# Edge attention of a graph layer in batches of four groups of 256 edges

**Profiler page.** How to read it: one execution, slowest core, us unless ns; L and a number is a source line. 1 busy time by engine, 2 the same in 40 slices (tenths; PEclk the granted TensorE clock), 3 DMA queues, 4 the chain that set the end, 5 groups by cost and what they waited for, 6 DMA issues and landing times.

```text
span 3396.9 us, 41056 instructions
## 1 busy us (share of the span) xinstructions
PE 2132.6 (63%) x8676; PEld 1622.2 (48%) x8676; DVE 1636.3 (48%) x4650; ACT 851.2 (25%) x2223; POOL 1988.4 (59%) x2008
## 2 busy tenths in 40 slices
PE   0577766455544554399738777787765743888860
PEld 0355444233333333277525466666654433777750
DVE  7543443455667534400164367777765855000007
ACT  0222211000000002022124456565554120222210
POOL 0577777677777777777545477777765200111125
PEclk9988888676676665599968989989999855999985
DMA  4010000444444521223110144333389111555543
GB/s 106 16 24 2 1 1 2 128 129 127 126 127 131 90 25 44 66 83 122 56 33 17 34 105 102 103 103 103 102 84 77 11 38 37 161 165 169 168 121 96
DMA packets 161702, 274.73 MB, mean 81 GB/s; under 512 B 65017, under 2 KB 96730, under 8 KB 160503
## 3 DMA queue, kind: packets, MB, share of 16 engines
q0 software_dynamic: 86080, 152.04, 21.8%
q1 hardware_dynamic: 59444, 107.48, 9.9%
q10 hardware_dynamic: 16128, 14.69, 1.3%
HBM read 240.59 MB, written 33.38 MB: 81 GB/s over the span
## 4 chain that ended last, share of the span: by engine, by line
PE 30%; POOL 22%; DVE 14%; issue 14%; DVEq 9%; DMA 8%; ACT 2%; POOLq 1%; ACTq 1%; SPq 0%; PEldq 0%
POOL slot L703 15%; PE bank L1124 9%; PE bank L1134 8%; DMA SCR<-tab,gi 6%; PE bank L790 6%; POOL SCR L765 4%; POOL SCR L1219 2%; DVE SCR L1495 2%; DVEq L1501 2%; DVE WD L1566 2%; DVE SCR L1537 1%; PE bank L1347 1%; DVEq L660 1%; PE bank L1352 1%; POOLq L222 1%
## 5 line engine op out<-in xcount | busy, mean ns | idle before, releaser
L765 POOL DMA_INDIRECT SCR<-tab,gi x960 | 937.5, 977 | 350.3 <-issue 256.3
L703 POOL DMA_INDIRECT slot<-rec,place x782 | 784.5, 1003 | 338.0 <-issue 237.4
L790 PE MATMUL bank<-SCR 128*125 128x256 f32 x896 | 302.2, 499 | 307.4 <-DVE SCR L772 209.9
L790 PEld LDWEIGHTS bank<-SCR 128*125 128x125 f32 x896 | 214.0, 250 | 394.7 <-DVE SCR L772 246.2
L1193 DVE TENSOR_TENSOR xnT<-bank,xnT 128x256 f32<-128x256 f32 x112 | 47.5, 424 | 622.5 <-PE bank L1134 622.5
L1095 POOL DMA_INDIRECT xnT<-hrow,idxX x112 | 107.7, 961 | 406.2 <-PE bank L1113 297.5
L1124 PE MATMUL bank<-xnT,SCR 128*128 128x256 f32 (+1 forms) x896 | 310.5, 509 | 45.9 <-ACT xnT L1157 36.7
L1124 PEld LDWEIGHTS bank<-xnT,SCR 128*128 128x128 f32 x896 | 250.9, 324 | 99.8 <-issue 57.2
L1592 PE MATMUL bank<-SCR,WD 128*125 128x256 f32 x1024 | 265.9, 404 | 24.7 <-ACT WD L1580 23.9
L1134 PE MATMUL bank<-SCR 128*128 128x256 f32 x1152 | 261.0, 383 | 18.5 <-ACT SCR L1164 18.5
L1134 PEld LDWEIGHTS bank<-SCR 128*128 128x128 f32 x1152 | 215.0, 190 | 59.0 <-ACT SCR L1164 23.2
(11 more groups left out here) (272 smaller groups left out, 3594.0 us busy)
## 6 DMA issues: line engine op xcount, KB each, us to landing
SCR<-in_L_ffn_w SPq DMA_DIRECT2D x80, 512.0 KB
SCR<-in_L_ffn_w SPq DMA_DIRECT2D x16, 1024.0 KB
SCR<-tab,gi POOLq DMA_INDIRECT x960, 2.8
ys<-xnT ACTq DMA_DIRECT2D x112, 128.0 KB, 2.5
slot<-rec,place POOLq DMA_INDIRECT x782
XN<-in_edge_attr SPq DMA_DIRECT2D x48, 256.0 KB, 3.2
hrow<-SCR SPq DMA_DIRECT2D x10, 625.0 KB
xnT<-in_L_ffn_b SPq DMA_DIRECT2D x48, 128.0 KB
```

The source lines that it names most:

```text
L703: p.indirect_dma_start(table, bass.IndirectOffsetOnAxis(ap=place[0:lanes, c:c + 1], axis=0), rec[0:lanes, c, :], None).then_inc(S(f"sent{q ...
L765: p.indirect_dma_start(dst[:, u, :], None, table, bass.IndirectOffsetOnAxis(ap=gi[:, u:u + 1], axis=0)).then_inc(S(f"e_g{w}"), 16)
L790: t.matmul(psum[2 + w % 4][0:R, 0:D], s0[:, u, :], g0[:, u, :], start=(k == 0), stop=(k == GT0 - 1)).then_inc(S("e0_sum"), 1)
```

**Old kernel.**

| what | before |
|---|---|
| time, median of 3 runs | 3390.41 us (3389.38 to 3393.69) |
| time of the profiled execution | 3398.72 us |
| span of its trace | 3396.9 us |
| TensorE (PE) busy | 2132.6 us, 63% of the span |
| VectorE (DVE) busy | 1636.3 us, 48% |
| ScalarE (ACT) busy | 851.2 us, 25% |
| GpSimd (POOL) busy | 1988.4 us, 59% |
| edge stage: first gather to last summing matmul | 1944.6 us to 2670.4 us |
| a stretch of that stage, 2060 to 2300 us: busy | PE 192.01, DVE 190.17, ACT 144.32, POOL 182.78 us |
| granted TensorE clock in that stretch | 0.94 of full speed |

**Computes.**

```python
z = h @ W_func.T
concat_z = jnp.concatenate([z[edge_src], z[edge_dst], w], axis=-1)
e = leaky_relu(concat_z @ W_att.T, negative_slope=0.01)[:, 0]
m = segment_max(e, edge_dst, num_segments=N)
e_exp = jnp.exp(e - m[edge_dst])
denom = segment_sum(e_exp, edge_dst, num_segments=N)
alpha = e_exp / denom[edge_dst]
agg = segment_sum(alpha[:, None] * z[edge_src], edge_dst, num_segments=N)
```

**Change tried.** The groups of this stage shrink from four tiles to two (256 edges), and their number is rounded up to whole batches of eight tiles: 440 tiles, 220 groups, 55 batches of four groups. All loops of the stage are unrolled. The gathers take their row numbers straight from `slots_`, into a ring of four batches. The mask is one compare on VectorE over eight tiles, one ScalarE pass for each tile that subtracts a large number where the destination differs and adds the score, and one transposition on TensorE. The maximum of four groups is taken together: two reductions of two groups each, then operations on four columns, with the running maximum as a scan that starts anew where the block changes (`blk_new`). The destinations' own scores for every group, `dG`, come from one matmul at the end of the stage before. The denominator is summed as one more column of the row, by the matmul that sums the rows.

```diff
-GT0, GT1 = 2, 4
+GT0, GT1 = 2, 2
 EU = 16
-EU1 = 32
+TB = 8
+RING1 = 4
...
-G1 = -(-slots(E, NT, GT1) * GT1 // EU1) * EU1 // GT1
+G1 = -(-slots(E, NT, GT1) * GT1 // TB) * TB // GT1
...
+        def v_block_changes(v):
+            v.tensor_scalar(blk_is[:, :], gbF[0:NT, 0:G1], lane[0:NT, 0:1], None, ALU.is_equal)
+            v.memset(blk_new[:, 0:1], 0.0)
+            v.tensor_tensor(blk_new[:, 1:G1], gbF[0:R, 1:G1], gbF[0:R, 0:G1 - 1], ALU.not_equal)
+            v.drain()
+            v.tensor_scalar(blk_new[:, 1:G1], blk_new[:, 1:G1], FAR, None, ALU.mult)
+            v.drain()
...
+            t.wait_ge(S("a1_zr"), done(NT // U5 - 1, U5 - 1))
+            t.transpose(psum[0][0:NT, 0:R], dcol[:, :], ident[0:R, 0:R]).then_inc(S("a1_dt"), 1)
+            t.wait_ge(S("a1_dT"), 1)
+            t.matmul(psum[1][0:R, 0:G1], dT[0:NT, :], blk_is[:, :], start=True, stop=True).then_inc(S("a1_dg"), 1)
...
-                    a.copy(zrow[:, u, :], psum[2 + 4 * (u % 2)][0:R, 0:ROW1]).then_inc(S("a1_zr"), 1)
+                    a.copy(zrow[:, u, 0:D + 1], psum[2 + 4 * (u % 2)][0:R, 0:D + 1])
+                    a.copy(dcol[:, ds(i * U5 + u, 1)], psum[2 + 4 * (u % 2)][0:R, D + 1:D + 2]
+                           ).then_inc(S("a1_zr"), 1)
...
+        NB1, GB = T1 // TB, TB // GT1
...
+        def scores(b, pair):
+            return psum[2 * (b % 2) + pair][0:R, :]
+        def p_edges1(p):
+            for t in range(T1):
+                b = t // TB
+                if t % TB == 0 and b >= RING1:
+                    p.wait_ge(S("e1_sum"), GB * (b - RING1 + 1))
+                    p.sem_inc(S("holds_waits"), 1)
+                p.indirect_dma_start(g1[:, t % (RING1 * TB), :], None, tab1,
+                                     bass.IndirectOffsetOnAxis(ap=slots_[:, t, 1:2].bitcast(I32), axis=0)
+                                     ).then_inc(S(f"e1_in{b % RING1}"), 16)
+        def v1_far(v, b):
+            if b >= 2:
+                v.wait_ge(S("e1_x"), TB * (b - 1))
+            v.tensor_tensor(far[:, b % 2, :].rearrange("p (k r) -> p k r", k=TB),
+                            iota[:, 1:R + 1].unsqueeze(1).broadcast_to([128, TB, R]),
+                            slots_[:, b * TB:(b + 1) * TB, 0].unsqueeze(2).broadcast_to([128, TB, R]), ALU.not_equal)
+        def v1_scores(v, b):
+            first = b % RING1 * TB
+            v.wait_ge(S(f"e1_in{b % RING1}"), 16 * TB * (b // RING1 + 1))
+            v.tensor_tensor(gs[:, b % 2, :], g1[:, first:first + TB, D], slots_[:, b * TB:(b + 1) * TB, 2], ALU.add
+                            ).then_inc(S("e1_gs"), 1)
+        def v1_max(v, b):
+            for pair in range(2):
+                v.wait_ge(S("e1_dt"), 2 * b + pair + 1)
+                v.tensor_reduce(gmx[:, b % 2, 2 * pair:2 * pair + 2],
+                                scores(b, pair).rearrange("p (w e) -> p w e", w=2), AX_X, ALU.max)
+            v.drain()
+            g, q = slice(b * GB, (b + 1) * GB), b % 2
+            after = slice(b * GB + 1, (b + 1) * GB + 1)
+            v.tensor_tensor(gmx[:, q, :], gmx[:, q, :], dG[:, g], ALU.add)
+            v.drain()
+            v.scalar_tensor_tensor(lk[:, q, :], gmx[:, q, :], 0.01, gmx[:, q, :], ALU.mult, ALU.max)
+            v.drain()
+            v.tensor_tensor_scan(mrun[:, after], blk_new[:, g], lk[:, q, :], mrun[:, b * GB:b * GB + 1],
+                                 ALU.add, ALU.max)
+            v.drain()
+            v.tensor_tensor(fall[:, q, :], mrun[:, g], blk_new[:, g], ALU.add)
+            v.tensor_tensor(bsA[:, q, :], dG[:, g], mrun[:, after], ALU.subtract)
+            v.scalar_tensor_tensor(bsB[:, q, :], dG[:, g], 0.01, mrun[:, after], ALU.mult, ALU.subtract)
+            v.drain()
+            v.tensor_tensor(fall[:, q, :], fall[:, q, :], mrun[:, after], ALU.subtract).then_inc(S("e1_max"), 1)
+        def v1_prob(v, b):
+            for pair in range(2):
+                j = 2 * b + pair
+                v.wait_ge(S("e1_exp"), j + 1)
+                v.tensor_tensor(E1[:, j % 2, :], E1[:, j % 2, :], E2[:, j % 2, :], ALU.max).then_inc(S("e1_p"), 1)
+        def v1_acc(v, b, blocks):
+            for w in range(GB):
+                g = b * GB + w
+                v.drain()
+                v.wait_ge(S("e1_sum"), g + 1)
+                a = turn(AGGW[:, ds(blocks[w], 1), :])
+                v.scalar_tensor_tensor(a, a, rsc[:, b % 2, w:w + 1], psum[6 + g % 2][0:R, 0:ROW1], ALU.mult, ALU.add
+                                       ).then_inc(S("e1_acc"), 1)
         def v_e1(v):
-            seed(v, "e1_p", "e1_acc", n=GU)
-            v.tensor_scalar(nkey[:, :], slots_[:, :, 0], -BIG, None, ALU.mult)
-            v.drain().then_inc(S("e1_nkey"), 1)
-            settled = (EVERY, v1_settled)
-            skewed(v, (-2, v1_scores), (0, v1_max), settled, (0, v1_leaky), (-2, v1_onehot), settled,
-                   (0, v1_new), (1, v1_prob), settled, (0, v1_shift), (3, v1_acc), settled, (0, v1_keep))
+            v.wait_ge(S("a1_dg"), 1)
+            v.tensor_copy(dG[:, :], psum[1][0:R, 0:G1])
+            v.memset(mrun[:, 0:1], FAR)
+            v1_far(v, 0)
+            for b in range(NB1 + 1):
+                if b < NB1:
+                    v1_scores(v, b)
+                if b >= 1:
+                    if (b - 1) % 2 == 0:
+                        n = min(2, NB1 - (b - 1))
+                        loaded = load_blocks(gblk1, (b - 1) * GB, n * GB)
+                    v1_acc(v, b - 1, loaded[(b - 1) % 2 * GB:][:GB])
+                if b < NB1:
+                    v1_max(v, b)
+                    if b + 1 < NB1:
+                        v1_far(v, b + 1)
+                    v1_prob(v, b)
         def a_e1(a):
-            seed(a, "e1_exp", "e1_ps", n=GU)
-            for w in range(GU):
-                a_rows(a, "e1", 0, w)
-            a.wait_ge(S("e1_nkey"), 1)
-            skewed(a, (-2, a1_far), (0, a1_exp), (1, a1_turned), (2, a1_rows))
+            for b in range(NB1):
+                q = b % 2
+                a.wait_ge(S("e1_gs"), b + 1)
+                if b >= 2:
+                    a.wait_ge(S("e1_dt"), 2 * (b - 1))
+                for k in range(TB):
+                    a.activation(xe[:, q, k, :], far[:, q, k * R:(k + 1) * R], ACT.Identity,
+                                 bias=gs[:, q, k:k + 1], scale=-BIG).then_inc(S("e1_x"), 1)
+                a.wait_ge(S("e1_max"), b + 1)
+                a.activation(rsc[:, q, :], fall[:, q, :], ACT.Exp)
+                for pair in range(2):
+                    j = 2 * b + pair
+                    if j >= 2:
+                        a.wait_ge(S("e1_pt"), j - 1)
+                    for w in range(2):
+                        at = slice(w * GS, (w + 1) * GS)
+                        u = 2 * pair + w
+                        a.activation(E1[:, j % 2, at], scores(b, pair)[:, at], ACT.Exp, bias=bsA[:, q, u:u + 1])
+                        k = a.activation(E2[:, j % 2, at], scores(b, pair)[:, at], ACT.Exp, bias=bsB[:, q, u:u + 1],
+                                         scale=0.01)
+                    k.then_inc(S("e1_exp"), 1)
+                for pair in range(2):
+                    j = 2 * b + pair
+                    a.wait_ge(S("e1_pt"), j + 1)
+                    if j >= 2:
+                        a.wait_ge(S("e1_sum"), 2 * (j - 1))
+                    a.copy(Ps[:, j % 2, :, :], psum[4 + j % 2][:, :].rearrange("p (k r) -> p k r", k=2 * GT1)[:, :, 0:R]
+                           ).then_inc(S("e1_ps"), 1)
         def t_e1(t):
-            seed(t, "e1_dt", "e1_pt", n=GU)
-            t.sem_inc(S("e1_sum"), GT1 * GU)
-            skewed(t, (-1, t1_mask), (2, t1_sum), (1, t1_turn))
+            for b in range(NB1):
+                for pair in range(2):
+                    if b >= 2:
+                        t.wait_ge(S("e1_exp"), 2 * (b - 2) + pair + 1)
+                    for k in range(2 * GT1):
+                        u = pair * 2 * GT1 + k
+                        t.wait_ge(S("e1_x"), b * TB + u + 1)
+                        j = t.transpose(scores(b, pair)[:, k * 128:(k + 1) * 128], xe[:, b % 2, u, :], ident[:, :])
+                    j.then_inc(S("e1_dt"), 1)
+                for pair in range(2):
+                    j = 2 * b + pair
+                    t.wait_ge(S("e1_p"), j + 1)
+                    if j >= 2:
+                        t.wait_ge(S("e1_ps"), j - 1)
+                    for k in range(2 * GT1):
+                        m = t.transpose(psum[4 + j % 2][:, k * 128:k * 128 + R], E1[:, j % 2, k * 128:(k + 1) * 128],
+                                        ident[0:R, 0:R])
+                    m.then_inc(S("e1_pt"), 1)
+                for pair in range(2):
+                    j = 2 * b + pair
+                    t.wait_ge(S("e1_ps"), j + 1)
+                    for w in range(2):
+                        g = 2 * j + w
+                        if g >= 2:
+                            t.wait_ge(S("e1_acc"), g - 1)
+                        for k in range(GT1):
```

(111 more changed lines are left out.)

**Effect.** Change in run time: +1.6%.

| what | before | after |
|---|---|---|
| time, median | 3392.05 us | 3445.88 us (3443.92 to 3448.27) |
| ratio after / before | | 1.0156, 95% interval 1.0140 to 1.0172 |
| span of the trace | 3396.9 us | 3442.1 us |
| edge stage: first gather | 1944.6 us | 1938.9 us |
| edge stage: last summing matmul | 2670.4 us | 2713.2 us |

The kernel became 1.6% slower. All of it is in the stage that the change touches: it starts 5.7 us earlier, takes 48.5 us more, and what comes behind it takes 2.4 us more (728.9 against 726.5 us), together the 45.2 us between the two spans.

A forecast was written before the change was run, and what follows sets the result against it. The serial chain of a batch was taken to bound the edge stage: 12.7 us from the rows, about 14 us with the clock, stage 770 us, some 10 us start and tail, kernel 54 us later at 3445 us; range 3350 to 3530 us.

The forecast's parts named there:

- the lost overlap costs more than the smaller padding saves: Edge attention of layer 1: engines wait for each other within a batch, about 14 us each; kernel 54 us later.
- the gathers keep off the end: Edge stage, GpSimd: 440 unrolled gathers at 1.24 us need about 546 us; a ring of four batches keeps them from limiting.
- the clock: TensorE in each batch of the edge stage: slower work after pauses, put at half a microsecond a batch.
- The rest: One edge-stage batch without the clock's half microsecond: the rows sum to 12.7 us, the batch with clock to about 14.
- some sums run slower: TensorE's sums after pauses of several us; four matmuls earlier took 1.72 us after a pause, 0.87 us later.
- The eight sums: TensorE's summing of one batch of eight tiles: 8 x 0.52 = 4.16 us on the chain.
- The price of 0.52 us a tile: TensorE's sums in the edge stage: time taken for each tile, giving 4.16 us for eight.
- The mask transpositions: TensorE in each edge-stage batch: 1.33 us for eight tiles, 0.17 us a tile, counted on the chain.
- The small operations: Each edge-stage batch: about ten small operations with drains, 1.6 us on the chain.
- the exponentials: ScalarE in each edge-stage batch: nine exponentials, 3.6 us, with 256 columns estimated at 0.42 us each.
- The start and the tail: Beginning and end of the edge stage, outside its 55 batches: some 10 us.
- The way to the other side: Edge stage: clock holds, small operations shorter; batch 12 us, stage 660, kernel 3335; chance of faster by over 0.2%: 0.27.

The follow-up runs named there:

- experiment 5: The changed kernel with twelve extra matmuls after every batch's mask transpositions and two more between its two turnings back, results unused: 3334.44 us, ratio 0.9832.

**Why the prediction was right, and where its terms were not.**

**The main cause.** The change puts the engines of the edge stage one behind the other: in each of 55 batches TensorE sums, then VectorE finds the maximum, then ScalarE takes the exponentials, and only then TensorE goes on. TensorE therefore pauses about 4.8 us in every batch, the granted clock falls to 0.50 before it goes on (in the batch above it was 1.00 up to 2312.40 us and 0.50 from 2312.80 us), and the next turning back and the first half of the sums run at that clock (1.10 instead of 0.65 us, and 1.72 instead of about 0.9 us for each of two groups). With matmuls of no use put into the pauses, and nothing else changed, the clock stayed at 0.99, a batch fell from 13.5 to 11.47 us and the kernel from 3446 to 3334 us, below the 3393 us of the kernel before beside it. So the slow clock turned a gain of 1.7% into a loss of 1.6%. The order is what lies behind it: with the same instructions, but the next batch's masks and maximum put ahead of this batch's sums, the kernel took 3281 us, its gathers following each other every 1.29 us; in that order the granted clock was 0.90 as well.

The granted clock was 0.75 in the middle of the stage (2100 to 2600 us) with the pauses, and 0.99 with matmuls in them.

**The step that held.** The prediction was that the lost overlap costs more than the smaller padding saves, with a batch of about 14 us, a stage of 770 us and a kernel of 3445 us. Measured were 13.53 us, 774.3 us and 3445.9 us. Its statement that the gathers keep off the end held too: with nine batches of padding added a batch cost 13.3 us, where its eight gathers need 10.0 us (1.25 us each).

**The terms that were mis-sized.** That the total came so close is luck: two errors of opposite sign cancelled, the clock 1.6 us a batch too low and the rest 2.0 us too high.

- The clock was put at half a microsecond in a batch; it costs 13.53 - 11.47 = 2.06 us. The prediction let "some sums run slower", but in every batch the sums of two of the four groups and the turning back do.
- The rest was put at 13.5 us, the batch of about 14 us without the clock, and is 11.47 us. The rows give 12.7 us of it; the other 0.8 us is a term that no run shows. The handoffs between engines took 0.02 to 0.13 us each with the pauses filled (experiment 5), about 0.2 us a batch in all. The eight sums take 3.65 us on the chain at a granted clock of 0.99 and not 4.16. The price of 0.52 us a tile was the busy time before, counted for every group of four tiles to the end of its last matmul: most groups took 1.99 us, 0.50 us a tile, while the 16 matmuls of a batch follow each other every 0.23 us; slower groups, of up to 3.46 us, are the rest. The mask transpositions (1.33 us) hardly lie on the path: they run while VectorE still accumulates, and the chain goes by that accumulation (0.48 us) and two reductions (1.20) instead of transpositions and one reduction (2.02). The small operations took 1.4 and not 1.6 us, and the exponentials 3.1 and not 3.6 (those over 256 columns follow each other every 0.36 to 0.37 us on the chain, where the author's estimate was 0.42).
- The start and the tail were put at some 10 us; 774.3 - 55 x 13.53 leaves 30 us, 9.8 of them in the one batch that an addition on GpSimd lengthens (last section).

**The way to the other side.** The prediction named it as a clock that holds and shorter small operations: a batch of 12 us, a stage of 660 us, a kernel of 3335 us. That is nearly the kernel with the filled pauses (11.47, 661.8 and 3334 us). What decided the sign was thus the clock, to which the sum had given the smallest of its terms.

**What the parts are worth.** With the tile count of before (512 instead of 440) the changed kernel took 5.1% more than the kernel before, so the smaller padding is worth about 120 us to it. Groups of 256 edges alone, with the order, the mask and the turns of eight groups as before, made the kernel 4.9% slower: a group of two tiles took 3.87 us on average where 3.4 us were expected: seven of eight take about 3.6 us, the eighth, at the turn of the loop, 5.65 us. Per eight tiles that is 15.5 us against 13.5 us in the change, so what the change does beside making the groups smaller is together a gain. About 1 us of these 2 us is the turn of the loop, which is gone with the unrolling; how much the batches of four, the mask, the scan and the denominator's column bring each was not tried.

**What to carry to other kernels.**

When a change makes stages run one after another, add the chain of one round, and price the first part of TensorE's work at half the clock, as it was granted here (0.50), if each round leaves it idle as here (4.84 us); the chain and the clock belong together, since TensorE's pause slowed its own work after it. Read the clock from the intervals at which its consumer takes results (1.72 then 0.9 us here), not only from the mean. The remedy is to reorder so that the next round's first half fills the pause (3281 us); matmuls of no use in the pause show the cause, and bring a part of it (3334 us).

**What was not expected of the hardware.**

Pauses much shorter than 4.8 us still cost clock: with nine extra matmuls in the long pause of each batch the longest pauses left on TensorE were 1.4 and 0.8 us in most batches and 1.8 us in some, the granted clock over the stage's middle was 0.91, and the stage gained 57.5 us (716.8 us) of the 112.5 that filling all pauses gave.

An addition over a large tile on GpSimd, near the end of the stage, held up VectorE. Timeline of the changed kernel:

```profile
2660.60 13.68 POOL L1838 TENSOR_TENSOR X<-X,g2b 125x6400 f32<-125x6400 f32 x1
2660.74 0.48 DVE L1565 SCALAR_TENSOR_TENSOR AGG<-AGG,SCR,bank 125x258 f32 x1 [1.24 <-PE bank L1647]
...
2664.39 9.92 DVE L1538 TENSOR_TENSOR SCR<-SCR 125x4 f32<-125x4 f32 x1
```

An operation on four columns, 0.165 us elsewhere, took 9.92 us and ended when GpSimd's did (2660.60 + 13.68 = 2674.28). The accumulations in between, which read the sums from their bank, took their usual 0.48 us. The kernel before lost more there: one of its one-hot operations, 0.34 us elsewhere, took 14.42 us beside the same addition, so this is no part of the loss. There too the operation ended with GpSimd's: the next one-hot started at 2642.9 us, and the addition ran from 2629.24 us for 13.66 us. By which mechanism the addition holds VectorE's operation up no run shows.
